# A recommendation tower with its layers in fp32, longer rings, three transposes for a turn, and gathers released one gram earlier

### Which function is being tuned?

```python
e = jnp.stack([tbl_0[ids[:, 0]], ..., tbl_25[ids[:, 25]]], axis=1)          # (2048, 26, 128)
combined = jnp.concatenate([dense[:, None, :], e], axis=1)                   # (2048, 27, 128)
interactions = jnp.einsum('bfd,bgd->bfg', combined, combined)
iu, ju = jnp.triu_indices(27, k=1)
z = jnp.concatenate([dense, interactions[:, iu, ju]], axis=1)                # 128 + 351
h = jnp.concatenate([z, dense], axis=1)                                      # 607
h = jnp.maximum(h @ W_top1 + b_top1, 0.0)                                    # 607 -> 512
h = jnp.maximum(h @ W_top2 + b_top2, 0.0)                                    # 512 -> 256
y = h @ W_top3                                                               # 256 -> 1
```

### Which lines change?

The layers use plain fp32 matmuls, one in place of three, so that weights, dense part, z and h1 are no longer split and their extra buffers go. The freed memory makes the ring of row slots 8 groups long (5 before), the ring of one-hots 10 (6) and that of ids 3 (2). `turned` and `pairs` share memory with z and h1, no more with the one-hots, so one-hots of a block no longer wait for the block before to have its pairs transposed. A turn is three transposes (one over all 128 partitions, two of 32 that put two parts right, behind a wait for the first) in place of four of 32. A block's gathers are released by the third gram of the block before, in place of the fourth. The planned times of the steps are set anew. The diff is cut to its core; what is left out is of the same kind (buffers, semaphores, and the weights' load without splits).

```diff
@@ -61,7 +61,7 @@
     GROUP = [grouped(list(range(BLOCK_LOOKUPS[t // IN_BLOCK], FEATURES))) for t in range(TILES)]
     GROUP_USES = [(t, e) for t in range(TILES) for e in range(len(GROUP[t]))]
     GROUP_NO = {use: n for n, use in enumerate(GROUP_USES)}
-    ROW_SLOTS = 5
+    ROW_SLOTS = 8
     WARM_UP = 22
     CHUNKS = 8
     GRAM_BANKS, IN_BANK = 4, 8
@@ -69,11 +69,9 @@
     SECOND, PAIR_WIDE = 32, 59
     KCH = [128, 128, PAIRS - 256, DIM]
     N1, N2 = HIDDEN1 // 128, HIDDEN2 // 128
-    HOTS = 6
-    LIDS = 2
+    HOTS = 10
+    LIDS = 3
     EMB_BANKS = 4
-    Z_SLOTS = H1_SLOTS = 2
-    PAIR_SLOTS = 4
 
     LOOKS = [(b, i) for b in range(BLOCKS) for i in range(BLOCK_LOOKUPS[b])]
 
...
@@ -97,7 +95,7 @@
         b, i = LOOKS[k]
         if b == 0:
             return 9.0 + 5.3 * (i + h / 2)
-        return begins(b) + 9.6 + 5.6 * (i + h / 2)
+        return begins(b) + 4.8 + 5.8 * (i + h / 2)
 
     def embed_time(t, e):
         g = GROUP_NO[t, e] - GROUP_NO[t // IN_BLOCK * IN_BLOCK, 0]
...
@@ -110,11 +108,7 @@
     at(-5, "weights_load")
     for k in range(len(LOOKS)):
         at(look_time(k - LIDS, 1) + 2.0 if k >= LIDS else -30 + k, "lids", k)
-        if k and LOOKS[k][1] == 0:
-
-            at(begins(LOOKS[k][0]) + 7.0, "hots", k, 0)
-        else:
-            at(look_time(k - 1, 1) + 0.02 if k else -6.5, "hots", k, 0)
+        at(max(look_time(k - 1, 1) + 0.02, begins(LOOKS[k][0]) + 4.0) if k else -6.5, "hots", k, 0)
         at(look_time(k, 0) + 0.02 if k else -6.4, "hots", k, 1)
         for h in range(2):
             at(look_time(k, h), "look", k, h)
...
@@ -130,27 +124,26 @@
         at(last_rows - 3.0, "gram", first)
         at(last_rows + 0.4, "turn", first)
         at(last_rows + 0.5, "gram", first + 1)
-        at(last_rows + 4.4, "gram", first + 2)
-        at(last_rows + 4.5, "turn", first + 1)
-        at(last_rows + 4.6, "pairs", first)
-        at(last_rows + 8.5, "gram", first + 3)
-        at(last_rows + 8.6, "turn", first + 2)
-        at(last_rows + 8.7, "pairs", first + 1)
-        at(last_rows + 12.7, "turn", first + 3)
-        at(last_rows + 12.8, "pairs", first + 2)
-        at(last_rows + 16.9, "pairs", first + 3)
+        at(last_rows + 4.1, "gram", first + 2)
+        at(last_rows + 4.2, "turn", first + 1)
+        at(last_rows + 4.3, "pairs", first)
+        at(last_rows + 7.7, "gram", first + 3)
+        at(last_rows + 7.8, "turn", first + 2)
+        at(last_rows + 7.9, "pairs", first + 1)
+        at(last_rows + 11.3, "turn", first + 3)
+        at(last_rows + 11.4, "pairs", first + 2)
+        at(last_rows + 14.6, "pairs", first + 3)
         after = ends(b)
         at(after + 0.1, "l1", b, 3)
         for c in range(3):
-            at(after + 6.5 + 0.1 * c, "z", b, c)
-            at(after + 8.5 + 3.0 * c, "l1", b, c)
+            at(after + 5.0 + 0.1 * c, "z", b, c)
+            at(after + 6.5 + 4.0 * c, "l1", b, c)
         for n in range(N1):
-            at(after + (15.0 + 0.7 * n if n < H1_SLOTS else 19.6 + 2.2 * (n - H1_SLOTS)), "h1", b, n)
-            at(after + 19.5 + 2.2 * n, "l2", b, n)
-        at(after + 27.5, "h2", b)
-        at(after + 28.5, "l3", b)
-    for j in range(6):
-        at(58 + 2 * j, "weights", j)
+            at(after + 16.0 + 1.0 * n, "h1", b, n)
+            at(after + 18.6 + 1.8 * n, "l2", b, n)
+        at(after + 25.5, "h2", b)
+        at(after + 27.0, "l3", b)
+    at(58, "weights")
     STEPS = [step for _, _, step in sorted(timed)]
     STEP_NO = {step: i for i, step in enumerate(STEPS)}
 
...
@@ -184,15 +178,14 @@
 
 
         room_at = nc.sbuf_base
-        room = sb("room", [128, 2 * (H1_SLOTS + Z_SLOTS) * BLOCK])
-        h1h = nc.alloc_sbuf_tensor_at("h1h", [128, H1_SLOTS, BLOCK], fp32r, offset=room_at)
-        h1l = nc.alloc_sbuf_tensor_at("h1l", [128, H1_SLOTS, BLOCK], fp32r, offset=room_at + H1_SLOTS * BLOCK * 4)
-        z_at = room_at + 2 * H1_SLOTS * BLOCK * 4
-        zh = nc.alloc_sbuf_tensor_at("zh", [128, Z_SLOTS, BLOCK], fp32r, offset=z_at)
-        zl = nc.alloc_sbuf_tensor_at("zl", [128, Z_SLOTS, BLOCK], fp32r, offset=z_at + Z_SLOTS * BLOCK * 4)
-        h2 = nc.alloc_sbuf_tensor_at("h2", [128, N2, BLOCK], fp32, offset=z_at)
-        w1_stage = nc.alloc_sbuf_tensor_at("w1_stage", [128, 5, HIDDEN1], fp32, offset=room_at)
-        w2_stage = nc.alloc_sbuf_tensor_at("w2_stage", [128, N1, HIDDEN2], fp32, offset=room_at + 5 * HIDDEN1 * 4)
+        room = sb("room", [128, 2 * SIDE * 32 + N1 * BLOCK])
+        turned = nc.alloc_sbuf_tensor_at("turned", [128, 2, SIDE, 32], fp32, offset=room_at)
+        z_x = nc.alloc_sbuf_tensor_at("z_x", [128, 3, BLOCK], fp32, offset=room_at)
+        h2 = nc.alloc_sbuf_tensor_at("h2", [128, N2, BLOCK], fp32, offset=room_at)
+        h1_at = room_at + 2 * SIDE * 32 * 4
+        pairs = nc.alloc_sbuf_tensor_at("pairs", [128, IN_BLOCK, PAIRS], fp32, offset=h1_at)
+        h1_x = nc.alloc_sbuf_tensor_at("h1_x", [128, N1, BLOCK], fp32, offset=h1_at)
+        w1_stage = nc.alloc_sbuf_tensor_at("w1_stage", [128, HIDDEN1], fp32, offset=h1_at)
 
 
         table_at = nc.sbuf_base
...
@@ -200,18 +193,10 @@
         raw = nc.alloc_sbuf_tensor_at("raw", [128, LOOKUPS, 2, CHUNKS * DIM], fp32, offset=table_at)
 
         rows = sb("rows", [128, ROW_SLOTS, 4, DIM])
-
-        hot_at = nc.sbuf_base
         hot = sb("hot", [128, HOTS, BLOCK], fp32r)
-        turned = nc.alloc_sbuf_tensor_at("turned", [128, 2, SIDE, 32], fp32, offset=hot_at)
-        pairs = nc.alloc_sbuf_tensor_at("pairs", [128, PAIR_SLOTS, PAIRS], fp32, offset=hot_at + 2 * SIDE * 32 * 4)
         lids = sb("lids", [128, LIDS, BLOCK], i16)
-        dense_h = sb("dense_h", [128, BLOCK], fp32r)
-        dense_l = sb("dense_l", [128, BLOCK], fp32r)
-        w1h = sb("w1h", [128, 4, HIDDEN1], fp32r)
-        w1l = sb("w1l", [128, 4, HIDDEN1], fp32r)
-        w2h = sb("w2h", [128, N1, HIDDEN2], fp32r)
-        w2l = sb("w2l", [128, N1, HIDDEN2], fp32r)
+        w1_sb = sb("w1_sb", [128, 4, HIDDEN1])
+        w2_sb = sb("w2_sb", [128, N1, HIDDEN2])
         gather_ids = sb("gather_ids", [128, TILES, len(GATHERED)], i32)
         w3_sb = sb("w3_sb", [128, N2])
         b1_sb = sb("b1_sb", [128, N1])
...
@@ -360,7 +330,7 @@
                     pool.wait_ge(ids_in, 16)
                 if t % IN_BLOCK == 0:
 
-                    wait(pool, grams_done, t)
+                    wait(pool, grams_done, t - 1)
                 for e, group in enumerate(GROUP[t]):
                     use = GROUP_NO[t, e]
                     wait(pool, embeds_done, use - ROW_SLOTS + 1)
...
@@ -439,39 +408,30 @@
 
             def l1(b, c):
                 if c == 3:
-                    high, low = dense_h[:, :], dense_l[:, :]
+                    x = dense_part
                     if b == 0:
-                        pe.wait_ge(w_low, 6)
+                        pe.wait_ge(weights_in, 16 * 9)
+                        pe.wait_ge(w1_sum, 1)
                     pe.wait_ge(turn_done, b * IN_BLOCK + 3)
-                    pe.wait_ge(dense_low, (b + 1) * IN_BLOCK)
                 else:
-                    slot = (3 * b + c) % Z_SLOTS
-                    high, low = zh[0:KCH[c], slot, :], zl[0:KCH[c], slot, :]
-                    pe.wait_ge(z_low, 3 * b + c + 1)
-                k = KCH[c]
+                    x = z_x[0:KCH[c], c, :]
+                    pe.wait_ge(z_ready, 3 * b + c + 1)
                 for n in range(N1):
-                    cols = slice(128 * n, 128 * n + 128)
-                    pe.matmul(layer_bank(n), w1h[0:k, c, cols], high, start=(c == 3), stop=False)
-                    pe.matmul(layer_bank(n), w1l[0:k, c, cols], high, start=False, stop=False)
-                    last = pe.matmul(layer_bank(n), w1h[0:k, c, cols], low, start=False, stop=(c == 2))
+                    last = pe.matmul(layer_bank(n), w1_sb[0:KCH[c], c, 128 * n:128 * n + 128], x,
+                                     start=(c == 3), stop=(c == 2))
                     if c == 2:
                         last.then_inc(h1_full, 1)
-                if c < 2:
-                    last.then_inc(l1_done, 1)
+                if c == 3:
+                    last.then_inc(dense_used, 1)
 
             def l2(b, n):
-                slot = n % H1_SLOTS
-                if n == 0:
-
-                    pe.wait_ge(h1_low, N1 * b + N2)
-                else:
-                    pe.wait_ge(h1_low, N1 * b + n + 1)
+
+                pe.wait_ge(h1_ready, N1 * b + max(n + 1, N2))
                 for m in range(N2):
-                    cols = slice(128 * m, 128 * m + 128)
-                    pe.matmul(layer_bank(m), w2h[:, n, cols], h1h[:, slot, :], start=(n == 0), stop=False)
-                    pe.matmul(layer_bank(m), w2l[:, n, cols], h1h[:, slot, :], start=False, stop=False)
-                    last = pe.matmul(layer_bank(m), w2h[:, n, cols], h1l[:, slot, :], start=False, stop=(n == N1 - 1))
-                last.then_inc(l2_done, 1)
```

(163 more changed lines are left out.)

### What does the profiler show before the change?

How to read it: one execution, slowest core, us unless ns; L and a number is a source line. 1 busy time by engine, 2 the same in 40 slices (tenths; PEclk the granted TensorE clock), 3 DMA queues, 4 the chain that set the end, 5 groups by cost and what they waited for, 6 DMA issues and landing times.

```text
span 441.4 us, 8222 instructions
## 1 busy us (share of the span) xinstructions
PE 365.7 (83%) x3404; PEld 299.3 (68%) x3404; DVE 257.7 (58%) x481; ACT 161.8 (37%) x358; POOL 263.4 (60%) x248
## 2 busy tenths in 40 slices
PE   6919995358789999968789999968789999968786
PEld 5717774248668877867668877867668877767663
DVE  3728995307855677707754677708754677708721
ACT  3405663312324543422414544422414544422323
POOL 6778888750477777750477777750477778750000
PEclk9878998859989999989989999989989999989999
DMA  7983221220012233220122223220122323210000
GB/s 245 390 241 76 55 63 50 69 55 3 25 49 69 68 80 84 82 63 3 30 57 65 67 72 91 78 61 3 33 58 64 69 74 85 65 43 3 1 1 0
DMA packets 19873, 30.76 MB, mean 70 GB/s; under 512 B 5657, under 2 KB 13977, under 8 KB 19836
## 3 DMA queue, kind: packets, MB, share of 16 engines
q0 software_dynamic: 7680, 15.74, 14.1%
q1 hardware_dynamic: 12148, 14.48, 10.8%
q10 hardware_dynamic: 8, 0.01, 0.0%
HBM read 30.21 MB, written 0.01 MB: 68 GB/s over the span
## 4 chain that ended last, share of the span: by engine, by line
POOL 49%; PE 22%; issue 16%; DVE 8%; ACT 3%; DMA 3%; POOLq 0%; ACTq 0%
POOL rows L370 49%; DVE turned L614 7%; PE emb_ps L424 5%; PE mix_ps L424 5%; DMA rows<-table,gather_ids 2%; PE emb_ps L404 2%; PE emb_ps L393 2%; PE emb_ps L394 1%; PE mix_ps L454 1%; PE mix_ps L456 1%; PE mix_ps L455 1%; PE mix_ps L471 1%; PE mix_ps L473 1%; PE mix_ps L472 1%; ACT emb L509 0%
## 5 line engine op out<-in xcount | busy, mean ns | idle before, releaser
L370 POOL DMA_INDIRECT rows<-table,gather_ids x240 | 262.5, 1094 | 129.1 <-issue 71.6
L596 DVE TENSOR_SCALAR hot<-lids,row_number 128x512 fp32r<-128x512 int16 x352 | 151.5, 490 | 41.5 <-PE emb_ps L394 23.6
L393 PE MATMUL emb_ps<-hot,table_hl 128*128 128x512 f32 x352 | 146.6, 416 | 20.1 <-DVE hot L596 20.0
L394 PE MATMUL emb_ps<-hot,table_hl 128*128 128x512 f32 x352 | 141.0, 401 | 0.0
L393 PEld LDWEIGHTS emb_ps<-hot,table_hl 128*128 128x128 f32 x352 | 67.9, 193 | 42.1 <-issue 13.7
L499 ACT ACTIVATE emb<-emb_ps 128x512 f32<-128x512 f32 x44 | 50.6, 1151 | 88.0 <-PE emb_ps L394 87.9
L394 PEld LDWEIGHTS emb_ps<-hot,table_hl 128*128 128x128 f32 x352 | 68.3, 194 | 12.2
L509 ACT ACTIVATE emb<-emb_ps 128x512 f32<-128x512 f32 x64 | 44.7, 698 | 65.8 <-PE emb_ps L404 65.8
L404 PE MATMUL emb_ps<-ident,rows 128*128 128x128 f32 x256 | 41.8, 289 | 27.6 <-DMA rows<-table,gather_ids 27.6
L404 PEld LDWEIGHTS emb_ps<-ident,rows 128*128 128x128 f32 x256 | 32.9, 148 | 36.8 <-DMA rows<-table,gather_ids 30.1
L604 DVE TENSOR_TENSOR dense_l<-emb_ps,dense_h 128x128 fp32r<-128x128 f32 x16 | 6.2, 389 | 68.9 <-ACT emb L509 68.5
(11 more groups left out here) (49 smaller groups left out, 258.3 us busy)
## 6 DMA issues: line engine op xcount, KB each, us to landing
lids<-ids_looked_up SPq DMA_DIRECT2D x44, 128.0 KB, 3.1
raw<-table SPq DMA_DIRECT2D x11, 512.0 KB, 10.6
rows<-table,gather_ids POOLq DMA_INDIRECT x240, 2.7
rows<-dense SPq DMA_DIRECT2D x16, 64.0 KB, 1.8
w_stage<-w_pairs SPq DMA_DIRECT2D x2, 256.0 KB
w_stage<-w_dense SPq DMA_DIRECT2D x2, 256.0 KB
w_stage<-w SPq DMA_DIRECT2D x1, 512.0 KB
w_stage<-w_pairs SPq DMA_DIRECT2D x1, 190.0 KB
```

The costliest lines, as they stand in the source:

```text
L370: pool.indirect_dma_start(out=rows[:, use % ROW_SLOTS, q, :], out_offset=None, in_=tables[GATHERED[g]], in_offset=bass.IndirectOffsetOnAxi ...
L393: pe.matmul(bank[:, :], table_hl[:, i, 0, cols], hot[:, n % HOTS, :], start=(c == 0), stop=False)
L394: pe.matmul(bank[:, :], table_hl[:, i, 1, cols], hot[:, n % HOTS, :], start=False, stop=(c == CHUNKS - 1)).then_inc(hot_used, 1)
L596: dve.tensor_scalar(hot[:, n % HOTS, :], lids[:, k % LIDS, :], row_number[:, c:c + 1], None, ALU.is_equal).then_inc(hot_ready, 1)
```

### What were the times without the change?

| What | Value |
|---|---|
| Time, median of 3 runs | 451.86 us (450.84 to 452.35) |
| Profiled execution, its own time | 443.18 us |
| Its span in the trace | 441.4 us |
| TensorE matmul (PE) busy | 365.7 us, 83% |
| GpSimd (POOL) busy | 263.4 us, 60% |
| VectorE (DVE) busy | 257.7 us, 58% |
| ScalarE (ACT) busy | 161.8 us, 37% |
| Chain that ended last: gathers on POOL | 49% of the span |
| Chain that ended last: turns on DVE | 7% of the span |

### What did the forecast say?

It took each block's serial chain of sixty gathers, landing, grams and turns as the bound: 17 + 3.8 - 6 - 1 = about 14 us, plus a little from weight splits, gave 437 us from 451.86 us; range 430 to 446 us.

### Did it help?

New time over old: 0.9572, so faster.

The kernel after takes 429.34 us, median of 10 runs (425.94 to 430.35), against 449.99 us for 10 runs of the kernel before (444.35 to 453.06): a ratio of 0.9572 with a 95% interval from 0.9527 to 0.9616. The profiled executions, 441.4 us and 424.8 us long, differ by 16.6 us. That of before was faster than all its timed runs, so the traces show where the time went, and the timed runs how much.

The account below looks back on a forecast made before the run.

Parts of the forecast that it names:

- The gathers start 4.8 us sooner: Between blocks: released after the third gram, the next block's gathers start about 4.8 us sooner (8.8 us less a 4.0 us gram).
- The dense split before that gram: Before a block's second gram: the dense split goes, put at 0.8 us.
- Longer rings of rows cannot quicken that: GpSimd's gathers: about one per 1.3 us with no long wait, so longer rings of rows bring no speed-up.
- TensorE becomes nearly the limit: Middle blocks: TensorE, 83% busy, gets more work in a shorter period; its 20.0 us of one-hot waits shrink.
- The price of fp32: TensorE's layers: the 24 fp32 matmuls of a block cost about 5 us more, in the tail too.
- 2 us per block given back: Middle blocks: more TensorE work and some delayed embeds take back 2 us per block, 6 us in all.
- 5.6 us were to leave the path: Each of three blocks: 4.8 us from the earlier release and 0.8 us from the dense split, 17 us in all.
- the sum: Whole kernel: 17 + 3.8 - 6 - 1 = about 14 us gained, plus a little from the first block's weight splits.
- A tail 3 us shorter: At the end: 3 us from three turns and 0.8 us from the split, with 1 us taken off in the sum.
- The shorter turns: At the end: three transposes of 1.04 us in place of four save some 1 us in each of three turns, 3 us.

### Why was the prediction right about the direction and too small in the gain?

The forecast was 437 us, 430 to 446 us, for a kernel that had measured 451.86 us. Measured were 429.34 us and a ratio of 0.9572 (0.9527 to 0.9616). Faster was right; the gain, forecast as 15 us, was about 20 us, and the time lies 0.7 us below the range; taken from 451.86 us, the ratio gives 432.5 us. Between the two traces the gain is 16.6 us: 13.8 us in the three middle blocks, where 11 us were forecast, nothing in the tail, where 2.8 us were forecast, and 2.8 us in the first block. That the errors in blocks and tail cancel is luck.

**The main cause.** Before, a serial cycle of 60 gathers, landing and grams set a block's length (98.6 to 99.1 us), and TensorE stood idle 11 us in each. The change starts the gathers one gram earlier, gives them slots to run on into, and takes waits off TensorE, so that TensorE, idle 3 us of a block, is now the limit (93.75 to 95.3 us). More than one part was needed. With the earlier release as its only change, the kernel before took 437.2 us against 447.98 us. With the release alone put back to the fourth gram, the kernel after took 435.05 us, and with the ring of row slots alone back at five groups 439.71 us. That the gathers' cycle set the length before is seen in the trace with the earlier release alone: in each of three blocks, what the block lost in length and what GpSimd took longer add up to 4.3 to 4.4 us, the time by which its gathers were released earlier (4.3 us from gram to gram).

**The gathers start 4.8 us sooner: right.** The traces show just that, from the start of the second gram (12.77 us before, 7.95 us after). The dense split before that gram, put at 0.8 us, gave about 0.6 us: a wait of 1.5 us became one of 0.85 us.

**"Longer rings of rows cannot quicken that": the step that failed.** The step put the longer ring at nothing. It was read from the kernel before, whose gathers waited 0.3 us for slots in a middle block. In the kernel after, the fp32 layers, in their new order, stand ahead of the transposes that free the slots. With the ring of rows alone back at five groups the time was 439.71 us against 429.34 us: gathers stopped for 17.5 us, and TensorE waited 7.9 us for rows in the three middle blocks, where with eight groups it waits for none. With the rings of one-hots and ids short too it was 446.13 us. The rings don't quicken a gather (57 took 58.91 us after and 58.94 us before), but without them the rest of the change is nearly lost.

**TensorE becomes nearly the limit: right, and it became the limit.** The price of fp32 was put at 5 us a block. From the durations it is 7.9 us: twelve matmuls on z take 10.4 us in place of 36 of 0.23 us (8.3 us), eight of the second layer 6.9 us in place of 5.5 us, and the four on the dense part 7.2 us in place of 2.8 us. The last term was missed: a matmul that reads the dense vectors at their stride in `emb` took 1.8 us, one on contiguous data 0.87 us. With a contiguous tile read instead, the kernel took 421.73 us.

**2 us per block given back: right in sign, twice too large.** The three blocks got 4.8, 3.6 and 5.4 us shorter, 4.6 us on average where 5.6 us were to leave the path, so 1 us came back, and to TensorE's own work, as no wait for rows is left. TensorE's waits for rows, pairs, one-hots and the dense split, 10.2 us of a block, fell to 0.85 us; 2.2 us ahead of the third layer came new. With the waits went most stretches at half clock: six in the three middle blocks before, each 3.4 us long and so worth 1.7 us of TensorE's work, and one after. Five fewer are 8.5 us, which the sum had nowhere. It is part of why TensorE's busy time grew by 3.2 us a block and not by 7.9 us: 2.8 us of these 4.7 us. The rest is open. The windows of TensorE before, one without and one with such a stretch, and the one after:

```profile
core 0: us, PE busy (x), PEclk, DMA share, GB/s
189.50:193.20 3.70, 0.03 (x2) 1.00 0.32 79
193.20:199.30 6.10, 6.10 (x133) 0.72 0.19 48
```

```profile
188.30:192.30 4.00, 4.00 (x131) 1.00 0.13 38
```

TensorE waited 3.7 us for rows, then the granted clock was 0.72 on average (0.50 from 193.9 to 197.3 us, which is 1.2 GHz, against 2.4 GHz), and the first gram took 5.42 us. After, it came without that wait, at the full clock, and took 3.87 us. The Trainium skill, TensorE: Matmul & The Clock Gate, section "What's actually happening", says that the gate follows how busy the engine has been; the trace agrees, with 1.55 us lost in this gram.

**A tail 3 us shorter: wrong.** It took 42.1 us before and 42.0 us after. The last turn did get shorter, but TensorE spent the time of it on the dense part's 7.2 us, and the fp32 layers took the rest. With the dense part read from a contiguous tile the tail was 40.05 us. The shorter turns, put at 3 us in the tail, are worth 1.2 us there, and paid elsewhere: with four transposes again the kernel took 436.07 us, its middle blocks were 5.3 us longer, and TensorE waited for turns in every block.

What stays open: the 12.9 us that all parts but the release bring are split by no run into what the longer rings, the freed one-hots, the lost splits, the shorter turns and the new order would each give by itself; longer rings alone were not tried in the kernel before; and no trace shows the 4 us by which the timed gain exceeds that between the two traces, nor some 4 us of the 10.8 us that the earlier release alone gave.

### What carries over to other kernels?

When a serial cycle and a busy engine lie within a few per cent of each other, price a change by what each would be alone, and expect the parts not to add up: the earlier release gave 10.8 us in the kernel before and 5.7 us in the kernel after. A ring that never fills in the old order may fill in the new one, so count what stands ahead of the step that frees its slots. A wait on TensorE costs more than its length when the clock falls behind it, so removing a 3.7 us wait can also shorten the work that follows.

### What did the runs show of the hardware?

- An fp32 matmul of 512 columns took 0.87 us on contiguous data and 1.8 us when the moving operand stepped 59 elements (236 bytes). The Trainium skill, SBUF — State Buffer, section "Door 1: The DMA port swizzle", says that SBUF has lines of 16 bytes and that each access to a new line pays; the trace agrees, at about twice the time.
- A gather's issue on GpSimd took 0.94 us alone or beside transposes on VectorE and 4.27 us under ten one-hots in a row (4.22 and 4.09 us in the two blocks that followed). The Trainium skill, GPSIMD Engine Reference, section "Specifications", says that GpSimd shares its SBUF interfaces with VectorE and contends with its instructions in a two-port mode or with two SBUF inputs. The trace agrees as far as the gather's record lasted as long as the one-hots ran (4.27 us against 4.04 us); no run here shows which mode they ran in.
- A transpose of 128 partitions by 832 took as long as one of 32 partitions:

```profile
L546 DVE STREAM_TRANSPOSE turned<-emb_ps 32x832 uint32<-32x832 uint32 x16 | 16.8, 1049 | 0.4
...
L546 DVE STREAM_TRANSPOSE turned<-emb_ps 128x832 uint32<-128x832 uint32 x8 | 8.4, 1050 | 10.8 <-PE emb_ps L393 10.8
```
